# Identity multiplications on TensorE ahead of eight norms and at eight places inside the stages of a fused kernel

### Which function is being tuned?

```python
def _layernorm(x, axis=-1, eps=1e-05):
    m = jnp.mean(x, axis=axis, keepdims=True)
    v = jnp.var(x, axis=axis, keepdims=True)
    return (x - m) / jnp.sqrt(v + eps)
...
# for each of L0_conv, L0_ffn, L1_conv, L1_ffn, L2_conv, L2_ffn, L3_conv, L3_ffn:
#   x = x + part(layernorm of x over the channels)
```

### What was edited?

A helper multiplies the 128 x 128 identity by itself, `n` times, into a PSUM bank that holds nothing needed at that point. It is called with 12 ahead of the wait of each of the eight norms (`images_tensor` and `turn_tensor`), and with 10 to 20 at eight places inside the stages or at their ends. In the diff below each hunk's stage is added behind its line numbers.

```diff
@@ -27,6 +27,7 @@
+NORM_FILL = 12
@@ -156,6 +157,7 @@ images_tensor
     k = m.norms + 1
+    keep_warm(t, m, 2, NORM_FILL)
     t.wait_ge(m.sem("norm_out"), k)
@@ -197,6 +200,12 @@
+def keep_warm(t, m, bank, n):
+
+    for _ in range(n):
+        t.matmul(m.PS[:, bank, 0:P], m.ident[:], m.ident[:], start=True, stop=True)
@@ -446,6 +455,7 @@ l0_conv_stage
             last.then_inc(S("mixed_turned"), 1)
+            keep_warm(t, m, 2, 18)
             back_tensor(t, m)
@@ -666,6 +676,7 @@ l0_ffn_stage
             last.then_inc(S("logits"), 1)
+            keep_warm(t, m, 5, 10)
             t.wait_ge(S("const"), N_CONST)
@@ -772,6 +783,7 @@ l0_ffn_stage
+            keep_warm(t, m, 5, 14)
             dispatch(0)
@@ -1105,6 +1117,8 @@ l1_conv_stage
+            t.wait_ge(S("taken"), 4)
+            keep_warm(t, m, 4, 14)
             t.wait_ge(S("w"), 48)
             t.wait_ge(S("vrow"), 16 * R1)
@@ -1308,6 +1322,7 @@ l1_ffn_stage
+            keep_warm(t, m, 6, 10)
             t.wait_ge(S("gate"), 1)
@@ -1329,6 +1344,7 @@ l1_ffn_stage
             back_tensor(t, m, stacked=True)
+            keep_warm(t, m, 2, 20)
@@ -1610,6 +1626,7 @@ l2_conv_stage
                 last.then_inc(S("out"), 1)
+            keep_warm(t, m, 0, 14)
             back_tensor(t, m)
```

### What does the profiler show before the change?

One profiled execution on the slowest core, in us unless ns is written; L12 is line 12 of the kernel. 1 busy time (PEld: TensorE's weight loads), 2 busy tenths in 40 slices (PEclk: granted clock), 3 DMA queues, 4 the chain that ended last, 5 costly groups with the idle time before them and its releaser, 6 DMA issues. The chain is left out here.

```text
span 634.2 us, 8738 instructions
## 1 busy us (share of the span) xinstructions
PE 471.3 (74%) x2990; PEld 284.1 (45%) x2990; DVE 412.1 (65%) x1192; ACT 241.0 (38%) x370; POOL 158.6 (25%) x150
## 2 busy tenths in 40 slices
PE   3849258999995699473999778389994959969831
PEld 1648146676773485251443443244362433334410
DVE  2493375774554753579883587597135968887966
ACT  1310436752323841280554685247502424430011
POOL 2000100986873000201000795170001040511000
PEclk9999659999996899687799787769955978988975
DMA  3810003524103400501200000300002010000000
GB/s 82 178 45 0 0 2 104 154 78 125 44 1 84 56 1 0 179 9 37 67 1 1 1 2 2 75 26 1 1 0 78 2 45 2 0 2 1 1 1 17
DMA packets 21677, 23.83 MB, mean 38 GB/s; under 512 B 11348, under 2 KB 16451, under 8 KB 21248
## 3 DMA queue, kind: packets, MB, share of 16 engines
q1 hardware_dynamic: 21632, 23.26, 14.2%
HBM read 19.74 MB, written 0.26 MB: 32 GB/s over the span
## 5 line engine op out<-in xcount | busy, mean ns | idle before, releaser
L660 POOL TENSOR_SCALAR l0f_back<-l0w_iota,l0f_token 128x1024 fp32r<-128x1024 f16 x23 | 65.7, 2872 | 48.0 <-DVE l0f_token L962 38.4
L1494 POOL TENSOR_TENSOR l2c_den<-l2c_far,l2c_den 128x1024 f32<-128x1024 f32 x16 | 37.3, 2366 | 51.7 <-ACT l2c_den L1652 51.7
L983 DVE TENSOR_TENSOR l0f_hid<-l0f_silu,PS 114x512 f32<-114x512 f32 (+1 forms) x36 | 23.8, 662 | 35.3 <-ACT l0f_silu L834 35.2
L2565 DVE SCALAR_TENSOR_TENSOR l3g_ring<-l3g_rows,l3g_ad,l_countT 128x1024 f32<-128x1024 f32 (+1 forms) x36 | 39.0, 1158 | 7.1 <-PE PS L2778 6.4
L174 PE MATMUL PS<-ident,Xn 128*64 128x128 f32 x48 | 11.5, 421 | 31.8 <-DVE Xn L111 31.8
L834 ACT ACTIVATE l0f_silu<-PS 114x512 f32<-114x512 f32 (+1 forms) x36 | 20.8, 579 | 37.5 <-PE PS L734 36.2
L1503 PE MATMUL PS<-l2c_xp,l2c_wqkv 128*128 128x512 f32 x72 | 33.5, 619 | 0.8 <-ACT l2c_xp L129 0.8
L1086 PE MATMUL PS<-l1c_vrow,l1c_pos_w 112*128 112x256 f32 x112 | 27.9, 413 | 4.6 <-DMA l1c_vrow<-l1c_vimg 4.6
L1086 PEld LDWEIGHTS PS<-l1c_vrow,l1c_pos_w 112*128 112x128 f32 x112 | 22.8, 205 | 10.2 <-issue 5.8
L734 PE MATMUL PS<-l0f_xs,l0f_wr 64*114 64x128 f32 (+1 forms) x360 | 27.2, 281 | 0.0
L734 PEld LDWEIGHTS PS<-l0f_xs,l0f_wr 64*114 64x114 f32 (+1 forms) x360 | 22.4, 174 | 7.2 <-issue 6.1
(11 more groups left out here) (648 smaller groups left out, 1134.5 us busy)
## 6 DMA issues: line engine op xcount, KB each, us to landing
l0f_wr<-in_l_w SPq DMA_DIRECT2D x30, 170.5 KB
l0w_w<-in_l_w SPq DMA_DIRECT2D x16, 170.5 KB, 4.7
l0f_w2r<-l0w_w SPq DMA_DIRECT2D x15, 171.0 KB
l3k_edge<-in_edges SPq DMA_DIRECT2D x2, 1024.0 KB
l2c_wqkv<-in_l_wqkv SPq DMA_DIRECT2D x3, 384.0 KB
l0w_w<-in_l_w SPq DMA_DIRECT2D x8, 142.5 KB
l2f_raw<-in_l_w SPq DMA_DIRECT2D x2, 512.0 KB, 5.9
l1c_pos_w<-in_l_pos_w SPq DMA_DIRECT2D x1, 784.0 KB, 5.0
```

The source lines that it names most:

```text
L660: g.tensor_scalar(back[:, n % 4, :], ew.iota[:], token[:, c, k, at:at + 1], None, ALU.is_equal).then_inc(S("back"), 1)
L983: v.tensor_tensor(hid[0:HP, q % 2, 0:n, 2 * u:2 * u + 2, :].rearrange("p i k f -> p i (k f)"), silu[0:HP, r % 2, 0:n, :], m.PS[0:HP, unit_ ...
L1494: g_.tensor_tensor(den[:, u % R], heads(far, u), den[:, u % R], ALU.subtract).then_inc(S("exponent"), 1)
L2565: v.scalar_tensor_tensor(out=buffer(b, h)[:, part], in0=rows[:, h, part], scalar=ad[:, b, h:h + 1], in1=countT[:, b, part], op0=ALU.is_lt, ...
```

### How fast was the old version?

| | before |
|---|---|
| median of 3 runs, us | 636.53 (635.96 to 637.45) |
| the profiled execution: time, us | 635.85 |
| the profiled execution: span, us | 634.2 |
| TensorE busy, us (share of the span) | 471.3 (74%), 2990 instructions |
| TensorE weight loads, us | 284.1 (45%) |
| VectorE busy, us | 412.1 (65%) |
| ScalarE busy, us | 241.0 (38%) |
| GpSimd busy, us | 158.6 (25%) |
| mean granted TensorE clock, share of full speed | 0.851 |

### What was predicted before the run?

TensorE was taken to bound only parts of the kernel, waiting on VectorE chains between and restarting slow. Gains of 19 us, less 4 where VectorE, ScalarE or a transfer ends last, gave 621.5 us, range 613 to 630.

### What happened to the run time?

Run time went down by 1.2%.

The changed kernel takes 628.26 us (median of 4 runs, 625.96 to 630.25) against 636.25 us for the kernel before (4 runs, 634.78 to 637.45). The ratio is 0.9877, with a 95% interval of 0.9851 to 0.9904: 8.0 us less, where the prediction's likeliest case was 15 less.

A forecast was written before the change was run, and what follows sets the result against it.

The forecast's parts named there:

- the prediction's likeliest case: Whole kernel: 621.5 us, from 19 us of expected gains with 4 taken off.
- TensorE restarts slow after each wait: Between the parts it bounds, TensorE waits on VectorE chains; one convolution's slow start was put at 1.6 us.
- The two narrow projections: Gain term on the expected path: their time halved, worth 3.5 us.
- the position filters: Gain term: 84 filter passes lose 1.9 us to the slow start, to be won back.
- the two padded convolutions: Gain term on the expected path, worth 3.5 us.
- The expert dispatch: Gain term, estimated at 5 us together with the first attention projections, the gate and the last stage.
- the norms' transposes: Gain term: transposes of seven norms at about 0.8 us less each, 5 us after copies.
- took off 4 us for places where another engine ends last: Deduction from the 19 us, for places where VectorE, ScalarE or a transfer ends last anyway.
- multiplications that nobody waits for: Claim that the change's about 210 added multiplications hold nothing up.
- most norms follow fast work: Ahead of norms: fills stay short and fit; only the cold first may overrun, by half a microsecond.
- The two prices: Twelve fill products cost 2.8 us fast and 5.5 slow, against some 3.6 to 3.9 us a norm gives.
- The forecast's slower case: Every fill slow, overrunning eight norms and inner waits: about 645 us; slower by over 0.2% given 0.05.

### Why was the prediction right on the direction and expected nearly twice the gain?

**The cause of the gain was right, and is shown.** The forecast was a gain of 15 us, and the kernel gained 8.0. The forecast said that TensorE restarts slow after each wait and that identity products in the waits would take this away. With them the same transposes take 1.10 us for 1.92, the first 24 passes of a convolution 10.57 for 12.26, the first 84 filter passes 18.94 for 21.44. With as many products cut to 32 x 32 by 8 columns at the same places the transposes took 1.92 us again, the granted clock stayed at 0.50 (1.2 GHz) around the second norm and the kernel took 637.3 us against 635.75. So the main cause of the 8.0 us is the clock of the work behind the waits: with full-size products ahead of it, most of that work ran at 1.00 (2.4 GHz). The Trainium skill says in "TensorE: Matmul & The Clock Gate", Part 1, that slow is the default state and activity releases it, and that where the release falls varies from run to run. The traces agree: the first norm's twelve products, in three kernels that are the same up to there, took 4.51, 4.25 and 4.33 us, where all slow would be 5.46. The level that a fill finds varies as well: the third norm's fill ran at 0.50 in the whole change (5.46 us) and at 1.00 (2.92 us) in a kernel that differs only much later, by the missing fill at the end of the second mixture.

**Most terms of the gain were near; the norms' own was not.** The two narrow projections gave 3.2 us of the 3.5 forecast (3.58 to 2.04 and 3.58 to 1.95), the position filters 2.5 where 1.9 were forecast, the two padded convolutions 2.2 of 3.5 (1.7 and 0.5). The expert dispatch, up to the first expert product, gave 2.1 (8.28 to 6.15 us). But the norms' transposes, forecast at 5 us for seven norms, came to 1.0 us for all eight, counted from the start of the statistics to the end of the transposes. The filters' term was right in size without showing what it was meant to: with only the norms' fills, and nothing in the wait ahead of the filters, their first 84 passes took 18.93 us as well. By stretches, seven of ten gained 13.9 us together. The forecast took off 4 us for places where another engine ends last; most of the loss that was found, 8.3 us in three stretches, has other causes. That the measured 628.26 us lies inside the range, near its slow end, is in part luck.

**The step that failed: the added products were taken as work that nobody waits for.** The forecast called them multiplications that nobody waits for, and said that most norms follow fast work, so that a norm's fill would stay short and fit, overrunning by half a microsecond in the first norm alone. The two prices were right: 12 products cost 2.92 us fast (forecast 2.8) and 5.46 slow (5.5), and a norm leaves about 3.6. But five of eight fills ran wholly or mostly slow, not one, and the transposes behind them in TensorE's order started 5.1 us late in sum. One started cold and the others behind the meeting of the engines, the third norm's only 1.3 us after products that had run at 1.00; but three other fills began 1.3 to 2.5 us after the last product and were fast. Those three, ahead of the attention, the second mixture and the last convolutions, each have a fill at the end of the stage ahead, but so has the second norm, whose fill took 4.53 us. What decides in the single case was not settled. With eight products ahead of each norm none was late, in two kernels; in the one that also lacks the fill at the end of the second mixture the norms gained 5.7 us, where the forecast had 5, and the kernel took 624.75 us. The forecast's slower case, about 645 us, named this mechanism for every fill; it came true in part. (Its terms, 1.2 us in each of eight norms and 1 us in each of eight inner waits, add up to 17.6 us, so it took back some 9 without saying where.)

**A late meeting was missed altogether.** The 14 products behind the second mixture's last transposes are waited for by all engines: the stage ends only when TensorE is through. The next norm began 2.39 us after the end of the fill; in the kernel before it began 2.63 us after VectorE's addition. With only that fill taken out, the stretch from the turn back to the next norm's first instruction fell from 8.17 to 4.39 us, against 4.40 in the kernel before. A like fill of 20 products behind the gated mixture's last transposes did not hold up its stage: it ended at 289.03 and the next stage began at 291.51, because VectorE still had a norm of its own to compute, up to 290.96.

**What is left of the difference is open.** The last stretch of the profiled execution (the longest of four), where no fill stands, was 3.4 us longer than before (59.06 us against 55.66). TensorE's granted clock there was 0.81 over 18 us (585.95 to 603.95) in which it was 1.00 before (588.95 to 606.95). With the same instructions that stretch took 55.78 us without the end fill, 55.95 without norm fills and 55.79 with tiny products, but 57.80 with eight products ahead of each norm, 59.08 with eight and no end fill, and 59.67 with the norms' fills alone. So it was longer in four of the five kernels with full-size norm fills and in none of the three others. One execution of each does not show whether that is the change's doing or chance. In the gated mixture 0.9 of the 2.0 us lost is a collision of VectorE with GpSimd, below.

**Neither kind of fill makes the whole gain alone.** With only the fills inside the stages the kernel took 634.91 us (ratio 1.0017), with only the norms' 633.06 (0.9938), with both 628.26 (0.9877): the forecast added them up stage by stage as if each stood for itself. The first of these still holds the fill that ends the second mixture late, so it does not price the seven others.

### What carries over to other kernels?

Before filling an engine's waits, ask of each fill what stands behind it in that engine's order (a meeting of all engines waits for it too), and price it at the slow level, at which five of eight norm fills ran wholly or mostly here. A fill of twelve products ahead of a norm, which fits only when fast, gained 0.85 us here or lost up to 1.24, by the level at which it happened to run; eight products fitted in each of sixteen norms. Put fills where the wait is longer than the slow price, keep them out of a stage's last microseconds, and test with tiny products that the gain is the clock's.

### What did the runs show of the hardware?

**TensorE stayed at the lower level through 15.8 busy microseconds.** In the changed kernel TensorE was busy, by the profile, for the whole of a histogram's 15.8 us of float16 128 x 128 products, and the granted clock was 0.50 throughout:

```profile
451.00:466.80 15.80, 15.80 (x66) 9.66 (x65) 5.13 (x10) 0.00 (x0) 0.00 (x0) 0.50 0.00 1
```

Behind it came four transposes and the 14 float32 identity products of the stage's end, 467.71 to 472.66, and the next fill, 2.4 us later, took 2.92 us; with those 14 taken out it took 4.54. Which property of the products decides was not tried.

**A tiny VectorE instruction can wait for a GpSimd one.** In the changed kernel VectorE's scaling of 4 numbers in 64 partitions took 1.18 us, where it had taken 0.16 before:

```profile
258.30 1.26 POOL L1301 TENSOR_TENSOR l1f_lo<-l1f_raw,l1f_hi 128x512 fp32r<-128x512 f32 x1
...
258.40 1.18 DVE L1387 TENSOR_SCALAR l1f_mean<-l1f_mean 64x4 f32<-64x4 f32 x1
```

It ends 0.02 us after the GpSimd instruction (259.58 and 259.56). In the run without the end fill the same two ended at 259.28 and 259.26, and VectorE's took 0.29 us because it started later; before the change they ended at 265.67 and 265.65. The Trainium skill says in "SBUF — State Buffer", section "SBUF: two separate sides", that the two engines share a pair of ports that one of them holds for a whole instruction; these ends agree. Two engines shifted against each other were enough: from the norm's transposes to the logits behind this instruction it took 4.55 us (255.18 to 259.73) against 3.66 before (262.16 to 265.82).
